# One block for self- and cross-attention, with row scores and column scores of the first cross-attention batches inside the last self-attention batch

### Which function is being tuned?

```python
def attn(x, Q, K, V, O):                      # 16 heads of 64, causal, no scaling
    q, k, v = (einsum('nhm,btm->bnth', W, x) for W in (Q, K, V))
    attn = softmax(where(causal, einsum('bnqh,bnkh->bnqk', q, k), -1e10))
    z = einsum('bnqk,bnkh->bnqh', attn, v)    # then heads side by side
    return einsum('ma,bqa->bqm', O, z)

def xattn(q, ctx):                            # 16 heads of 8, 512 context tokens
    Q, K, V = proj(q, Wq, bq), proj(ctx, Wk, bk), proj(ctx, Wv, bv)
    scores = where(mask, finfo.min, rope(Q) @ rope(K).T)
    p = where(mask, 0, softmax(scores))
    return (p @ V) @ Wo.T + bo

def ffn(x):                                   # rms norm, 8 experts, the best 2 of each token
    ...

x = layernorm(x + attn(x)); x = layernorm(x + xattn(x, ctx)); x = layernorm(x + ffn(x))
```

### What was edited?

The two blocks become one, with one branch on the mask for each engine. The row items of batch 0 become side items of steps 0 to 7 of the last self-attention batch (one each, in the two ps banks with the other items), its shift an item of step 12, and the row items of batch 1 follow in steps 13 to 16, two each. The split of the queries of batch 2 moves from step 13 to step 15. The four column units and exponentials of batch 0 run in steps 14 to 17 (TensorE) and 15 to 18 (ScalarE). The probabilities of cross-attention share memory with y_T, v_T and x_T. The output projection of the last batch goes to a pd bank after the first product with the values. The loops over batches are unrolled.

```diff
+AHEAD, AHEAD_STEP = 4, 14
...
+        def last_steps(plan):
+
+            steps = {t: list(names) for t, names in STEP_ITEMS.items() if t < 13}
+            for rb, lo, n in ((0, 0, 8), (1, 13, 4)):
+                each = plan.rows // n
+                for t in range(n):
+                    steps[lo + t] = steps.get(lo + t, []) + [("row", rb, i) for i in range(each * t, each * (t + 1))]
+            steps[12] = [("shift", 0)] + steps[12]
+            return steps
...
-        def turn_bank(h):
-            return (psT, psS[0], psS[1], psT)[(h + 3) % 4]
+        def turn_bank(h, last):
+            return psT if last and h > 12 else (psT, psS[0], psS[1], psT)[(h + 3) % 4]
...
                 for t in range(H + 4):
-                    step(Place(B - 1, False, True), plan, t)
+                    step(pl, plan, t)
+                    if t == AHEAD_STEP:
+                        pe.wait_ge(masked, B * H + 4)
+                    if t == AHEAD_STEP + 1:
+                        pe.wait_ge(prob_T_copied, B * H - 4 + 2)
+                    if t >= AHEAD_STEP and t - AHEAD_STEP < AHEAD:
+                        columns_ahead(plan, t - AHEAD_STEP)
...
+        def rows_at(plan, b, u):
+            if plan.n == 1:
+                units = {(0, 2): (2, 0, 3), (0, 3): (2, 3, 6), (1, 0): (2, 6, 8),
+                         (1, 3): (3, 0, 2), (2, 0): (3, 2, 5), (2, 1): (3, 5, 8)}.get((b, u), (0, 0, 0))
...
+        def shift_at(plan, b, u):
+            return {(0, 1): 1, (1, 2): 2, (2 if plan.n == 1 else 1, 3 if plan.n == 1 else plan.units - 1): 3}.get((b, u))
...
         @block.sync
+            first_part.sync(sp)
+            def program(plan):
+                first_part.sync_program(sp)(plan)
+                load_shift(sp, g, 1)
+                load_shift(sp, g, 2)
+                sp.wait_ge(qparts3_ready, 1)
+                q_round(sp, g, B - 1, 16, q3_stored, q3_loaded)
+                for n in range(2):
...
+                load_shift(sp, g, 3)
...
         @block.gpsimd
+                shift_parts(nc, pool, g, plan, 2)
+                layer_norm(0)
+                shift_parts(nc, pool, g, plan, 3)
+                with pool.Fori(1, B) as b:
                     layer_norm(b)
...
         @block.tensor
                 def body(b):
                     for u in range(OUT_STEP + 1 if b == B else units):
+                        if b == 0:
+                            pv_unit(0, u)
+                            if u == 0:
+                                last_out()
+                            if u and u % n == 0:
+                                turn_z(0, u // n - 1)
...
+                            rows(b, u)
+                            if u == units - 1 and n == 1:
+                                last_turn()
+                            if shift_at(plan, 0, u) is not None:
+                                pe.wait_ge(row_max, (shift_at(plan, 0, u) + 1) * plan.rows + 2)
+                                turn_shift(nc, pe, g, shift_at(plan, 0, u), ps[0])
+                            continue
...
-                bodies(pe, body)
+                first_part.tensor_program(pe, lambda plan, u: col_unit(plan, 0, u))(plan)
+                for b in range(B + 1):
+                    body(b)
```

More of the change, by code:

```diff
@@ L344, in self_block, with __init__ @@
         COUNT_FIRST = {e: sum(by(n) == e for n in FIRST_ALL) for e in ("act", "dve")}
+        def last_steps(plan):
[6 more added lines that the diff above has]
+            return steps
         class Place:
-            def __init__(self, b, first, last):
+            def __init__(self, b, first, last, plan=None):
                 self.b, self.first, self.last = b, first, last
+                self.steps = STEP_FIRST if first else last_steps(plan) if last else STEP_ITEMS
+                self.names = [n for t in range(H + 4) for n in self.steps.get(t, ())]
+                self.lead = len(BEFORE) if first else 0
+                if first:
+                    self.names = FIRST_ALL
+                if last:
+                    self.rows = plan.rows
             def items(self, t):
-                return (STEP_FIRST if self.first else STEP_LAST if self.last else STEP_ITEMS).get(t, ())
-            def names(self):
-                return FIRST_ALL if self.first else ITEMS_LAST if self.last else ITEMS
+                return self.steps.get(t, ())
             def at(self, name):
-                return FIRST_ALL.index(name, len(BEFORE)) if self.first else self.names().index(name)
+                return self.names.index(name, self.lead)
             def bank(self, name):
@@ L364, in made @@
             def made(self, name):
-                return self.at(name) + 1 if self.first else self.b * NI + (NI_FIRST - NI) + self.at(name) + 1
+                n = sum(isinstance(m, str) for m in self.names[:self.at(name) + 1])
+                return n if self.first else self.b * NI + (NI_FIRST - NI) + n
             def base(self, eng):
@@ L371, in emptied_at @@
             def emptied_at(self, n):
-                names = self.names()
-                eng = by(names[n])
-                return eng, self.base(eng) + sum(by(m) == eng for m in names[:n + 1])
+                name = self.names[n]
+                if name[0] == "row":
+                    return row_max, name[1] * self.rows + name[2] + 1 + 2
+                if name[0] == "shift":
+                    return shift_copied, name[1] + 1
+                eng = by(name)
+                return (proj_act if eng == "act" else proj_dve), self.base(eng) + sum(
+                    isinstance(m, str) and by(m) == eng for m in self.names[:n + 1])
             def emptied(self, name):
@@ L464, in body @@
                                      k_parts_d[b, :, :, c, ks].rearrange("h d k -> d h k")).then_inc(ops_loaded, 16)
+                if pl.last:
+                    load_shift(sp, g, 0)
                 if not pl.first:
@@ L499, in body, with scalar @@
                         ch.done()
[L501 to L507, removed]
+                    if h == 9 and pl.last:
+                        shift_parts(nc, pool, g, plan, 0)
+            def program(plan):
+                body(Place(0, True, False), plan)
+                with pool.Fori(0, B - 2) as i:
+                    body(Place(i + 1, False, False), plan)
+                body(Place(B - 1, False, True, plan), plan)
+                shift_parts(nc, pool, g, plan, 1)
+            return program
+        def scalar(act):
             half = lambda w, n: w[n * H // 2:(n + 1) * H // 2].rearrange("(j two) h m -> (two h) j m", two=2)
@@ L564, in step @@
                 for name in pl.items(t):
-                    if by(name) != "act":
+                    if name[0] == "shift":
+                        copy_shift(nc, act, g, name[1], pl.bank(name))
+                    if not isinstance(name, str) or by(name) != "act":
                         continue
@@ L591, in program, with tensor @@
                 for t in range(H + 5):
-                    step(Place(B - 1, False, True), plan, t)
-            for_either(act, early_open, program)
-        @block.tensor
-        def _(pe):
+                    step(Place(B - 1, False, True, plan), plan, t)
+                    if H - 1 <= t < H - 1 + AHEAD:
+                        exps_ahead(plan, t - H + 1)
+            return program
+        def tensor(pe):
             def transposes(n, src):
@@ L624, in _, with y_proj, tensor_program @@
             pe.sem_inc(prob_T_ready, 4)
[L626 to L631, removed]
+            y_proj(pe, 0, 0, ps[0])
+            y_proj(pe, 0, 1, ps[1])
+            pe.wait_ge(proj_dve, 1)
+            y_proj(pe, 0, 2, ps[0])
+            pe.wait_ge(proj_dve, 2)
+            y_proj(pe, 0, 3, ps[1])
+        def y_proj(pe, b, j, bank):
+            for i in range(2):
+                last = nc.tensor.matmul(bank[:, i * S:(i + 1) * S], qk_T[:, 8 * i + j, :], x_T[:, bass.ds(b * S, S)],
+                                        start=True, stop=True)
+            last.then_inc(proj_ready, 1)
+        def tensor_program(pe, columns_ahead):
             def v_proj(n, bank):
@@ L644, in item @@
                 wait_bank(pe, pl, name)
-                if name[0] == "y":
-                    y_proj(b, int(name[1]), bank)
+                if name[0] == "row":
+                    if name[2] == 0:
+                        pe.wait_ge(ops_loaded, 16 * (OPS_FIXED + (2 + name[1]) * OPS_K + (1 + name[1]) * OPS_Q))
+                    row_scores_unit(nc, pe, g, plan, name[1], name[2], bank)
+                elif name[0] == "shift":
+                    turn_shift(nc, pe, g, name[1], bank)
+                elif name[0] == "y":
+                    y_proj(pe, b, int(name[1]), bank)
                 elif name[0] == "v":
@@ L764, in step @@
                 if t - 3 < H and (t >= 3 or not pl.first):
-                    turn(pl.b, t - 3)
+                    turn(pl.b, t - 3, pl.last)
                 for name in pl.items(t):
```

(186 more changed lines are left out.)

372 lines of the change are left out of this document (165 added, 207 removed).

### What did one profiled run look like?

One profiled execution on the slowest core, in us unless ns is written; L12 is line 12 of the kernel. 1 busy time (PEld: TensorE's weight loads), 2 busy tenths in 40 slices (PEclk: granted clock), 3 DMA queues, 4 the chain that ended last, 5 costly groups with the idle time before them and its releaser, 6 DMA issues. The chain is left out here.

```text
span 317.1 us, 7124 instructions
## 1 busy us (share of the span) xinstructions
PE 273.3 (86%) x2200; PEld 205.8 (65%) x2200; DVE 174.0 (55%) x731; ACT 162.7 (51%) x456; POOL 89.0 (28%) x196
## 2 busy tenths in 40 slices
PE   0888899999999999999868577899995999999990
PEld 0865677686867867686757566565563377766690
DVE  0577546476785569476675047465564262333255
ACT  1337776777676676867623023447554543334410
POOL 0013534446343453446330120113334000000003
PEclk9999999999999999999979699999999899999997
DMA  7900100001022100301030002910000000000002
GB/s 221 328 0 11 38 14 0 10 20 35 2 66 44 33 17 0 99 19 34 3 99 6 5 6 63 276 32 6 1 0 7 1 1 2 0 0 0 0 2 66
DMA packets 23357, 12.43 MB, mean 39 GB/s; under 512 B 7346, under 2 KB 23061, under 8 KB 23317
## 3 DMA queue, kind: packets, MB, share of 16 engines
q1 hardware_dynamic: 22066, 11.38, 13.5%
q10 hardware_dynamic: 1254, 0.60, 0.6%
HBM read 10.18 MB, written 1.70 MB: 37 GB/s over the span
## 5 line engine op out<-in xcount | busy, mean ns | idle before, releaser
L488 POOL TENSOR_TENSOR prob<-prob,rinv 128x128 f32<-128x128 f32 x64 | 25.9, 404 | 99.8 <-DVE rinv L850 99.6
L490 POOL TENSOR_TENSOR prob<-prob,rinv 128x256 f32<-128x256 f32 x64 | 39.5, 616 | 0.0
L843 DVE CUSTOM_DVE_ANT_0 prob<-pd,causal 128x128 f32<-128x128 f32 x64 | 18.2, 285 | 33.5 <-PE pd L723 16.3
L1199 DVE SCALAR_TENSOR_TENSOR k_op<-pd,comb,k_op 128x128 f32<-128x128 f32 x64 | 18.0, 344 | 32.1 <-PE pd L1111 32.1
L629 PE MATMUL ps<-x_T,big 128*128 (+1 forms) x128 | 31.3, 386 | 2.3 <-ACT ctx_T L569 1.2
L1111 PEld LDWEIGHTS pd<-k_op 128*128 128x128 f32 x256 | 29.8, 192 | 3.4 <-issue 3.3
L541 ACT ACTIVATE prob<-prob,nmax 128x256 f32<-128x256 f32 x64 | 31.9, 498 | 0.0
L548 ACT ACTIVATE prob_T<-px 128x384 f32<-128x384 f32 x32 | 15.7, 490 | 28.4 <-PE px L735 28.2
L1111 PE MATMUL pd<-k_op 128*128 (+1 forms) x256 | 29.9, 275 | 0.0
L539 ACT ACTIVATE prob<-prob,nmax 128x128 f32<-128x128 f32 x64 | 25.3, 395 | 6.2 <-DVE nmax L845 6.2
L245 DVE TENSOR_REDUCE nmaxx<-ps 128x4 f32<-128x512 f32 x32 | 21.2, 688 | 11.4 <-PE ps L237 10.0
(11 more groups left out here) (216 smaller groups left out, 592.9 us busy)
## 6 DMA issues: line engine op xcount, KB each, us to landing
q_op<-q_parts_d SPq DMA_DIRECT2D x12, 192.0 KB
big<-in_L_ffn_w SPq DMA_DIRECT2D x4, 512.0 KB, 7.7
k_op<-k_parts_d SPq DMA_DIRECT2D x36, 32.0 KB
q_parts_d<-q_parts SPq DMA_DIRECT2D x4, 192.0 KB, 1.9
y_T<-in_L_attn_Q SPq DMA_DIRECT2D x2, 256.0 KB, 4.1
z_T<-in_L_attn_K ACTq DMA_DIRECT2D x2, 256.0 KB, 4.7
x_n<-in_x SPq DMA_DIRECT2D x2, 256.0 KB, 6.1
big<-in_L_attn_V SPq DMA_DIRECT2D x1, 512.0 KB, 7.2
```

The source lines that it names most:

```text
L488: nc.gpsimd.tensor_tensor(prob[:, s, 0:P], prob[:, s, 0:P], rinv[:, s, 0:1].broadcast_to((P, P)), ALU.mult)
L490: nc.gpsimd.tensor_tensor(prob[:, s, P:3 * P], prob[:, s, P:3 * P], rinv[:, s, 1:2].broadcast_to((P, S)), ALU.mult).then_inc(prob_ready, 1)
```

### What were the times without the change?

| | us |
|---|---|
| median of 3 executions | 321.27 (319.46 to 321.67) |
| the profiled execution | 319.04 |
| its span in the profile | 317.1 |
| TensorE busy in it | 273.3 (86%) |
| VectorE busy | 174.0 (55%) |
| ScalarE busy | 162.7 (51%) |
| GpSimd busy | 89.0 (28%) |

### What happened to the run time?

The edit cost 2.5% of the run time.

| | before | after |
|---|---|---|
| median, us | 320.37 (318.63 to 321.67) | 326.74 (326.16 to 328.66) |
| ratio | | 1.0247 (95% interval 1.0203 to 1.0292) |
| span of the profiled execution, us | 317.1 | 326.9 |
| TensorE busy, us | 273.3 | 276.7 |
| mean granted clock | 0.973 | 0.952 |

The account below looks back on a forecast made before the run. TensorE has most work in the changed stretch but does not alone set the pace; block-change, maxima and x1c waits and a lowered clock count too. 321.3 - 13 + 5 = about 313, leaning to 312 us, range 304 to 319.

Parts of the forecast that it names:

- up to 8 us, of which I count 3 exposed: Before the last row scores, step 3 of batch 1: last queries' round trip behind the third shift's load costs 3 us.
- the projection warm: Output projection of the last batch: 3.77 + 2.81 us falls to about 3.6 at full clock, about 3 us gone.
- I count 2 us: Between end of batch 2 and first column scores of batch 3: last shift, with no batch in between, costs 2 us.
- About 13 us off the path: From 150 to 200 us: block switch about 4, cold projection about 3, maxima perhaps 4, x1c 1.9 us go.
- I count nothing net: Last self-attention batch: eight row items enter full steps, but the same products leave the drain; net cost nothing.
- The way to slower that the prediction named: Steps 0 to 7 maxima 5.6 us, round trip 8, last shift 5 outweigh 13: about 327 us; slower 0.09.

### Why was the prediction wrong?

It forecast 312 us (304 to 319) and the kernel took 326.7 us, against 320.4 before. The main cause is the trip of the last batch's queries through memory: a store of 1.96 us and three loads that take 4.31 us, for which TensorE now waits 6.9 us with nothing else to do, and a granted clock of 0.51 in the 8 us after. With the same program, but row scores of that batch that use other, long loaded queries, the kernel took 316.9 us, 9.8 us less, and 0.8% less than before the change. With all work kept, the queries made a step or two earlier and their store put ahead of another load in the queue, it took 319.5 us, level with before.

- **The step that failed: "up to 8 us, of which I count 3 exposed".** This is the prediction's price for the trip of the last queries, from their split into bf16 parts to their first use. The delay was read off the kernel before rightly: 8.2 us there, 9.7 us now (196.64 to 206.38 us). The exposed part was not 3 us but 6.9 us, and 9.8 us with what followed it. What was not read is what stood in front of the wait. Before, TensorE did row items, column scores and products with the values in those 8 us (it was busy 4.9 of the 6 us from 194 to 200). The change had drawn those column scores forward into the drain, and so took away the work that covered the trip. It also made the queries later, not sooner: the projection of the last batch began at nearly the same time and ended 2.8 us earlier, but the queries stood behind eight row maxima on VectorE, before behind three, and the split ended 2.7 us later than before.
- **The queue was seen, but not priced.** The prediction named that the load of the third shift stands ahead of the store of the queries in the same queue. That shift is ready only after step 2 of batch 1, so the store waited 2.6 us for it. With that order alone put right the kernel took 323.4 us, 3.3 us less.
- **The clock was left out of the cost.** It was counted as a gain (the projection warm, 3.1 us, as forecast), not as a price of each new wait. TensorE's products behind the 6.9 us wait ran at 1.2 GHz: 6.65 us busy at 0.51, so about 3.3 us lost (an estimate, half of that busy time; the column-score products there follow each other at 0.21 us, in the kernel before at 0.11 us). The wait and this, 10.2 us, are about the 9.8 us that went with them. The page "TensorE: Matmul & The Clock Gate" of the Trainium skill (Part 1, What's actually happening) says that "the default state is throttled, and activity releases the throttle", and under HAM oscillation that a wait for a DMA makes the products after it start cold; the trace agrees, with 0.51 after the wait and 1.00 in the same stretch, 206 to 214 us, of the kernel whose row scores did not wait for it.
- **The last shift, needed by the first column scores of the last batch: "I count 2 us" was right for the wait,** 2.2 us. The clock behind it was 0.73. With that shift turned one step earlier, on top of the earlier queries, the kernel took 316.5 us, in place of 319.5; the intervals of the two touch, so the size of that gain is not shown. The page "DMA: Bandwidth & Descriptors" of the Trainium skill (Anatomy of one DMA) gives about 2.0 us as the fixed cost of a DMA on GpSimd's path; this one stands in the sync queue, which that figure is not for, and took 2.65 us in the chain, so no run here tests the figure.
- **"About 13 us off the path" (block change, cold projection, waits for maxima and for x1c, the last batch's normed rows) went, and most of it came back as other waits.** Gone are the 4.0 us of the block change, 3.1 us of the projection, the 1.9 us for x1c and 3.0 of the 5.7 us for maxima, 12 us. Even with the wait for the queries taken away, only 2.6 us remained (316.9 against 319.5 of the kernel before, run beside it): 2.2 us for the shift, 1.1 for the values of batch 0, 1.0 for the rotated queries and 1.0 for a maximum in front of the turn of z came new, and the idle time before the experts grew from 2.8 to 4.5 us, 7.0 us together, and the clock stood at 0.79 behind the shift. The 2.4 us that are left between 12, 7.0 and 2.6 were not taken apart.
- **"I count nothing net" for the eight row items, moved out of the last steps of self-attention into earlier, full ones, was right as far as these runs show.** In the full steps they cost 7.2 us (319.5 without them, 326.7 with them), but in the last steps of the kernel before they cost 9.6 us by medians, 7.0 by profiles. The way to slower that the prediction named gave about 327 us, and that this is the measured time is luck: it held that the trip would be exposed, rightly (8 us, measured 6.9), but put the last shift at 5 us (measured 2.2) and the row items at a net cost of 5.6 us (none was found), and had no clock in it.

### What carries over to other kernels?

When work is drawn forward to fill one gap, look at which wait it used to cover: the chain of the last batch (projection, norm, queries, store, load) was no shorter than before (24.2 us from the start of the projection to the first row scores, now 28.1) and lost its cover. Issue the head of the longest chain first, ahead of work that has slack, and keep transfers that wait for a late semaphore out of the queue in front of it. Price an exposed wait of TensorE at its length plus what the products behind it lose at the lower clock; here 6.9 us cost 9.8.

### What did the runs show of the hardware that was not expected?

The profiled execution after the change lost time before any instruction that the change moved. From 33 to 40 us its clock was granted at 0.76, in the kernel before and in the profiles of all five variants of the new program at 1.00, though no variant moves any of TensorE's work that early. The context of batch 1 was copied at 57.6 us there, and between 55.8 and 56.3 us in the others. So some 1.5 us of the 9.8 us between the two spans belong to that one execution (328.66 us; the other three took 326.2 to 327.1 us) and not to the change.

The idle time in front of the experts, which the profile gives to no engine ("issue"), was not the same from kernel to kernel: TensorE waited 2.8 us there in the kernel before, 4.0 after the change, and 2.8 to 4.5 in the variants. No run took it apart; the cause is open.
